# A sparse attention kernel: the spread rows are closed by GpSimd with one comparison of distances, in a new order of the work

## The diff under test

ScalarE now writes |2j + 1 - 2*prefix - n| for every place j (one Abs over the odd numbers), and GpSimd compares this distance with n, in place. Before, ScalarE wrote relu(j + 1 - prefix), and VectorE took the minimum of that and (j < prefix + n). `place_rows` makes the new bias behind its other two operations. All tables of positions are new, and with them the order in which every engine takes its steps; `FINISH_ORDER` changes too.

```diff
-FINISH_ORDER = [[0, 1, 2, 3, 4, 5, 6, 7, 8, 9, 10, 11, 12, -1, 13, 14],
-                [0, 1, 2, -1, 3, 4, 5, 6, 7, 8, 9, 10, 11, 12, 13, 14]]
-VECTOR_STEPS = 378
+FINISH_ORDER = [[0, 1, 2, 3, 4, 5, 6, 7, 8, 9, 10, 11, -1, 12, 13, 14],
+                [-1, 0, 1, 2, 3, 4, 5, 6, 7, 8, 9, 10, 11, 12, 13, 14]]
+VECTOR_STEPS = 363
...
-GATHERER_STEPS = 156
+GATHERER_STEPS = 171
...
+            def spread_rows(u):
+
+                pool.wait_ge(spread_opened, u + 1)
+                for i in range(2):
+                    width = (SHARED_FIRST[u], SHARED[u])[i] * P
+                    last = nc.gpsimd.tensor_scalar(mem["spread"][u][i][:, 0:width], mem["spread"][u][i][:, 0:width],
+                                                   mem["n"][u % 2][:, i:i + 1], None, ALU.is_lt)
+                last.then_inc(spread_ready, 1)
...
-                    last = nc.scalar.activation(mem["spread"][u][i][:, 0:width], mem["count_up"][:, 0:width], ACT.Relu,
+                    last = nc.scalar.activation(mem["spread"][u][i][:, 0:width], mem["odd"][:, 0:width], ACT.Abs,
                                                 bias=mem["from_place"][u % 2][:, i:i + 1], saturate=False)
...
-                nc.vector.tensor_scalar(mem["from_place"][u % 2], prefix, -1.0, 1.0, ALU.mult, ALU.add).then_inc(placed, 1)
                 nc.vector.tensor_tensor(reach, prefix, n, ALU.add).then_inc(placed, 1)
                 nc.vector.tensor_copy(mem["row_list"][u % 2][:, :, 17], prefix)
-
-            def spread_rows(u):
-
-                dve.wait_ge(placed, 2 * u + 2)
-                dve.wait_ge(spread_opened, u + 1)
-                for i in range(2):
-                    width = (SHARED_FIRST[u], SHARED[u])[i] * P
-                    last = nc.vector.scalar_tensor_tensor(mem["spread"][u][i][:, 0:width], mem["count_up"][:, 0:width],
-                                                          mem["reach"][:, 2 * u + i:2 * u + i + 1],
-                                                          mem["spread"][u][i][:, 0:width], ALU.is_lt, ALU.min)
-                last.then_inc(spread_ready, 1)
+                nc.vector.scalar_tensor_tensor(mem["from_place"][u % 2], prefix, -2.0, n, ALU.mult, ALU.subtract)\
+                    .then_inc(placed, 1)
...
-            nc.gpsimd.iota(mem["count_up"][:, :], pattern=[[1, MOST * P]], base=0, channel_multiplier=0,
+            nc.gpsimd.iota(mem["odd"][:, :], pattern=[[2, MOST * P]], base=1, channel_multiplier=0,
                            allow_small_or_imprecise_dtypes=True).then_inc(made, 1)
```

More of the change, by code:

```diff
@@ L102 @@
 HEAD2_ORDER = [1, 2, 3, 4, 5, 0, 6, 7]
-FINISH_ORDER = [[0, 1, 2, 3, 4, 5, 6, 7, 8, 9, 10, 11, 12, -1, 13, 14],
-                [0, 1, 2, -1, 3, 4, 5, 6, 7, 8, 9, 10, 11, 12, 13, 14]]
-VECTOR_STEPS = 378
+FINISH_ORDER = [[0, 1, 2, 3, 4, 5, 6, 7, 8, 9, 10, 11, -1, 12, 13, 14],
+                [-1, 0, 1, 2, 3, 4, 5, 6, 7, 8, 9, 10, 11, 12, 13, 14]]
+VECTOR_STEPS = 363
 VECTOR = {
     "moments1": (
-        0, 4, 7, 18),
+        0, 4, 10, 23),
     "logit_weights": (
@@ L113 @@
     "refine1": (
-        2, 6, 15, 26),
+        2, 6, 16, 27),
     "normalise": (
-        3, 12, 16, 24, 27, 28, 30, 38, 184, 198, 218, 231, 234, 237, 240, 242),
+        3, 7, 20, 21, 28, 31, 32, 37, 122, 150, 170, 200, 206, 220, 225, 227),
     "keep_values": (
-        8, 10, 19, 20, 23, 29, 31, 32, 34, 36, 37, 40, 41, 43, 44, 46),
+        8, 13, 14, 19, 25, 26, 29, 30, 35, 36, 39, 40, 41, 42, 43, 44),
     "keep_edges": (
-        9, 11, 13, 14, 17, 21, 22, 25),
+        9, 11, 12, 15, 17, 18, 22, 24),
@@ L121 @@
     "find_words": (
-        33, 45, 51, 56, 66, 79, 91, 104, 117, 130, 146, 158, 166, 175, 195),
+        33, 46, 52, 56, 62, 76, 90, 103, 115, 127, 139, 151, 161, 172, 188),
     "find_neighbours": (
-        35, 47, 53, 59, 71, 83, 96, 108, 126, 135, 150, 161, 172, 178, 200),
+        34, 47, 53, 57, 63, 77, 91, 104, 116, 129, 140, 152, 162, 173, 189),
     "place_rows": (
-        39, 52, 60, 73, 84, 95, 105, 118, 131, 144, 155, 165, 176, 189, 203),
-    "spread_rows": (
-        42, 54, 65, 78, 89, 97, 109, 124, 136, 148, 160, 167, 183, 194, 207),
+        38, 50, 55, 60, 74, 88, 99, 109, 121, 133, 144, 156, 167, 178, 192),
@@ L129 @@
     "split_s": (
-        48, 243),
+        45, 228),
+    "select": (
+        48, 54, 58, 70, 82, 94, 105, 118, 130, 141, 153, 163, 174, 187, 199),
     "finish": (
-        49, 244),
-    "select": (
-        50, 57, 67, 80, 92, 102, 114, 128, 140, 151, 162, 173, 186, 197, 211),
+        49, 229),
     "fill_row": (
-        55, 246),
+        51, 231),
     "edge_slopes": (
-        58, 69, 81, 94, 106, 115, 127, 139, 152, 164, 177, 187, 206, 208, 219, 258, 275, 290, 301, 308, 313, 322,
-        329, 335, 341, 347, 353, 359, 365, 371),
+        59, 64, 75, 87, 97, 107, 119, 131, 142, 155, 166, 177, 190, 205, 207, 244, 261, 275, 282, 287, 296, 304,
+        311, 320, 326, 332, 338, 344, 350, 356),
@@ L140 @@
     "mask": (
[5 rows of a table removed]
[5 rows of a table added]
     "divide": (
-        75, 90, 100, 110, 123, 137, 147, 159, 170, 182, 196, 201, 216, 217, 222, 226, 297, 298, 302, 317, 318, 321,
-        323, 330, 336, 342, 348, 354, 360, 366, 372, 376),
+        78, 92, 106, 117, 128, 138, 149, 158, 169, 176, 186, 197, 202, 204, 214, 219, 288, 294, 295, 302, 303, 310,
+        312, 318, 319, 327, 333, 339, 345, 351, 357, 361),
     "update": (
-        93, 107, 122, 125, 129, 149, 153, 163, 174, 185, 199, 204, 220, 224, 227, 230, 299, 300, 307, 319, 320, 324,
@@ L151 @@
-        328, 334, 340, 346, 352, 358, 364, 370, 375, 377),
+        86, 98, 113, 126, 132, 143, 154, 165, 183, 184, 191, 201, 213, 215, 217, 222, 293, 300, 301, 308, 309, 316,
+        317, 324, 325, 331, 337, 343, 349, 355, 360, 362),
     "moments2": (
-        138, 188, 202, 225, 229, 233, 236, 239),
+        114, 137, 157, 185, 198, 216, 221, 224),
     "refine2": (
-        141, 191, 205, 228, 232, 235, 238, 241),
+        120, 148, 168, 196, 203, 218, 223, 226),
     "edge_sums": (
-        245,),
+        230,),
@@ L158 @@
     "mask_dense": (
-        247, 248, 249, 250, 251, 252, 253, 254, 255, 256, 257, 259, 260, 267, 268, 269, 270, 271, 272, 273, 274,
-        276, 277, 283, 284, 285, 286, 287, 288, 289, 291, 292),
+        232, 233, 234, 235, 236, 237, 238, 239, 240, 241, 242, 243, 245, 246, 247, 248, 249, 250, 251, 252, 253,
+        254, 255, 256, 257, 258, 259, 260, 273, 274, 276, 277),
 }
@@ L164 @@
     "pack": (
[3 rows of a table removed]
[3 rows of a table added]
     "relu": (
-        3, 13, 17, 26, 30, 32, 36, 44, 199, 200, 217, 225, 229, 232, 238, 242),
+        3, 7, 21, 23, 30, 32, 37, 44, 169, 207, 214, 219, 225, 230, 239, 243),
     "keep_row": (
-        4, 235),
+        4, 233),
     "root1": (
-        0, 2, 7, 21),
+        0, 2, 11, 24),
     "root2": (
-        145, 193, 204, 219, 224, 226, 230, 234),
+        120, 141, 159, 185, 206, 222, 229, 234),
     "keep_edges": (
-        6, 9, 11, 12, 15, 16, 23, 24),
+        6, 8, 10, 12, 15, 16, 19, 20),
     "weigh": (
-        75, 86, 97, 107, 116, 126, 134, 146, 155, 166, 177, 189, 208, 210, 215, 291, 309, 310, 315, 318, 319, 328,
-        329, 332, 335, 338, 341, 344, 347, 350),
+        77, 83, 89, 99, 107, 115, 126, 136, 146, 157, 168, 177, 198, 211, 215, 308, 309, 310, 311, 312, 317, 322,
+        326, 332, 335, 338, 341, 344, 347, 350),
     "keep_values": (
-        201, 206, 207, 209, 220, 222, 227, 228, 231, 233, 236, 239, 243, 245, 247, 249),
+        213, 216, 217, 221, 223, 227, 228, 231, 232, 235, 236, 240, 244, 246, 248, 250),
     "spread_from": (
-        43, 65, 80, 91, 99, 106, 115, 128, 137, 149, 157, 165, 176, 194, 205),
+        43, 61, 69, 79, 90, 101, 109, 118, 129, 139, 148, 158, 171, 179, 201),
     "slope_dense": (
[3 rows of a table removed]
[3 rows of a table added]
     "weigh_dense": (
[3 rows of a table removed]
[3 rows of a table added]
     "elu_relu": (
-        92, 102, 110, 120, 130, 143, 151, 160, 170, 182, 197, 202, 211, 212, 216, 221, 311, 313, 316, 320, 322, 324,
-        326, 330, 333, 336, 339, 342, 345, 348, 351, 353),
+        94, 104, 114, 125, 132, 142, 150, 160, 170, 176, 186, 204, 208, 210, 218, 224, 313, 315, 316, 320, 321, 325,
+        328, 330, 331, 336, 339, 342, 345, 348, 351, 353),
     "elu_exp": (
-        93, 103, 111, 121, 131, 144, 152, 161, 171, 183, 198, 203, 213, 214, 218, 223, 312, 314, 317, 321, 323, 325,
-        327, 331, 334, 337, 340, 343, 346, 349, 352, 354),
+        95, 105, 116, 127, 133, 143, 151, 161, 172, 178, 187, 205, 209, 212, 220, 226, 314, 318, 319, 323, 324, 327,
+        329, 333, 334, 337, 340, 343, 346, 349, 352, 354),
 }
@@ L202 @@
     "turn_h": (
-        0, 11, 16, 26, 30, 34, 37, 43, 215, 219, 235, 241, 244, 246, 250, 252),
+        0, 4, 20, 25, 32, 36, 39, 47, 188, 221, 227, 235, 241, 244, 250, 252),
     "row": (
-        1, 248),
+        1, 247),
     "value": (
```

(41 more changed lines are left out.)

## The computation

```python
def layer(h, adj, W, a):
    Wh = h @ W
    a1, a2 = a[:128, 0], a[128:, 0]
    e = (Wh @ a1)[:, None] + (Wh @ a2)[None, :]
    e = jnp.where(e > 0, e, 0.2 * e)
    e = jnp.where(adj > 0, e, -9e15)
    return jax.nn.elu(jax.nn.softmax(e, axis=1) @ Wh)

def reference(x, adj, W0, a0, W1, a1):
    h = jnp.maximum(layernorm(x), 0.0)
    x = x + layer(h, adj, W0, a0)
    h = jnp.maximum(layernorm(x), 0.0)
    x = x + layer(h, adj, W1, a1)
    return x
```

## Where the time went without the edit

| what | value |
|---|---|
| time, median of 3 runs | 349.07 us |
| the profiled execution: its own time | 351.64 us |
| the profiled execution: its span | 350.0 us |
| busy share of the span: PE / DVE / ACT / POOL | 65% / 75% / 70% / 45% |
| GpSimd's 124 indirect DMAs | 124.1 us busy, 1001 ns each |
| GpSimd's 32 dense multiplies of 256 columns (two inputs, fp32) | 22.6 us busy, 728 ns each |
| ScalarE's 64 packs | 127.4 us busy, 1994 ns each |
| granted TensorE clock, mean | 0.913 |

### Its profile

The page is one execution under the profiler, slowest core; times in us unless marked ns, Lnnn a source line. Parts: engine busy times, 40 slices in busy tenths (PEclk is TensorE's granted clock), DMA queues, the critical chain, the costliest instruction groups (busy, mean ns, idle before and its releaser), DMA issues.

```text
span 350.0 us, 6269 instructions
## 1 busy us (share of the span) xinstructions
PE 227.1 (65%) x1874; PEld 198.2 (57%) x1874; DVE 261.7 (75%) x1174; ACT 244.8 (70%) x415; POOL 158.0 (45%) x244
## 2 busy tenths in 40 slices
PE   0476667666876768857659777654776768666653
PEld 0355556555765557746538566553666668655542
DVE  2899787974987885968676999999527667476864
ACT  1479999996998989979879993453899602032322
POOL 8300022178775444442214428500037877777760
PEclk9989999969699998999978999996968999988995
DMA  5999999999999999999999901401322223353431
GB/s 172 357 385 398 381 397 348 367 409 406 321 419 417 395 382 421 319 406 401 367 388 406 368 12 23 102 9 32 105 77 51 44 46 93 59 110 84 87 84 46
DMA packets 30818, 84.82 MB, mean 242 GB/s; under 512 B 3712, under 2 KB 20608, under 8 KB 22592
## 3 DMA queue, kind: packets, MB, share of 16 engines
q1 hardware_dynamic: 26816, 76.03, 56.8%
q0 software_dynamic: 3968, 8.39, 11.2%
HBM read 77.98 MB, written 6.42 MB: 241 GB/s over the span
## 4 chain that ended last, share of the span: by engine, by line
DMA 28%; ACT 20%; POOL 17%; issue 15%; DVE 10%; PE 4%; SPq 4%; POOLq 0%; ACTq 0%; DVEq 0%
DMA room<-in_adj 22%; POOL room L487 17%; ACT room L783 11%; DMA table<-room 4%; DMA room<-table,idx 3%; ACT d_room L810 2%; SPq L432 2%; ACT room L771 1%; PE psum L551 1%; DVE general_small L921 1%; ACT general_small L751 1%; PE psum L658 1%; ACT d_room L816 1%; DVE e_room L1122 1%; PE psum L530 1%
## 5 line engine op out<-in xcount | busy, mean ns | idle before, releaser
L487 POOL DMA_INDIRECT room<-table,idx x124 | 124.1, 1001 | 115.4 <-DVE idx L1087 44.2
L783 ACT ACTIVATE room<-room,minus_half 128x2048 fp8e4<-128x2048 int32 x64 | 127.4, 1994 | 16.0 <-DMA room<-in_adj 10.5
L589 PE MATMUL psum<-room,powers 128*128 128x256 fp8e4 x480 | 66.8, 286 | 44.3 <-ACT room L783 42.6
L589 PEld LDWEIGHTS psum<-room,powers 128*128 128x128 bf16 x480 | 44.8, 102 | 58.2 <-ACT room L783 25.1
L658 PE MATMUL psum<-room,e_room 128*128 128x132 f32 x416 | 60.7, 295 | 12.6 <-DVE e_room L1116 10.0
L658 PEld LDWEIGHTS psum<-room,e_room 128*128 128x128 f32 x416 | 55.1, 205 | 14.6 <-DVE e_room L1116 11.4
L498 POOL TENSOR_TENSOR d_room<-d_room,room 128x256 f32<-128x256 f32 x32 | 22.6, 728 | 65.4 <-ACT d_room L816 65.3
L798 ACT ACTIVATE weight<-weight 128x3 f32<-128x3 f32 (+4 forms) x30 | 6.0, 200 | 44.6 <-DVE weight L1105 44.6
L650 PE MATMUL psum<-layer,fill_part 128*128 128x132 f32 x120 | 22.6, 323 | 16.2 <-DVE h_buf L1141 15.7
L1122 DVE TENSOR_SCALAR e_room<-row_numbers,row_of,weight 128x256 f32<-128x256 f32 x84 | 31.9, 422 | 0.0
L650 PEld LDWEIGHTS psum<-layer,fill_part 128*128 128x128 f32 x120 | 18.3, 219 | 19.1 <-DVE h_buf L1141 18.1
(11 more groups left out here) (137 smaller groups left out, 433.7 us busy)
## 6 DMA issues: line engine op xcount, KB each, us to landing
room<-in_adj SPq DMA_DIRECT2D x64, 1024.0 KB, 9.1
table<-room SPq DMA_DIRECT2D x16, 264.0 KB, 5.5
x_sb<-in_x SPq DMA_DIRECT2D x8, 256.0 KB, 9.8
out_x<-x_sb SPq DMA_DIRECT2D x16, 128.0 KB, 2.2
room<-table,idx POOLq DMA_INDIRECT x124, 3.5
layer<-in_L_gnn_a SPq DMA_DIRECT2D x2, 128.0 KB, 7.4
layer<-in_L_gnn_W SPq DMA_DIRECT2D x2, 64.0 KB, 4.8
```

What stands on the lines that cost most here:

```text
L487: nc.gpsimd.indirect_dma_start(rows_of(layer, u, c), None, tables[layer][:, :], bass.IndirectOffsetOnAxis(ap=mem["idx"][:, e:e + 1], axis= ...
L589: last = nc.tensor.matmul(words(u, i), powers[:, s, :], of, start=(s == 0), stop=(s == PLANES - 1))
L783: nc.scalar.activation(packed[tile % PACK_RING][:, h * HALF:(h + 1) * HALF], adj_sb[m % ADJ_RING], ACT.Sign, bias=mem["minus_half"], accum ...
```

## On the chip

Run time went down by 3.0%.

The kernel takes 339.85 us (median of 10 runs, 337.14 to 343.74) against 349.89 us for the kernel before in the same runs. The ratio is 0.9697, with a 95% interval of 0.9646 to 0.9747. The forecast was 346.9 us with a range from 343.8 us: the direction was right, and the gain is more than four times as large as foretold (10.0 against 2.2 us). Medians are of all runs, and ratios of the fast ones alone (within 1.5% of the fastest of the same kernel), which in the last three experiments leaves five of the 13 runs of the kernel before (345.9 to 350.6 us, where the median of all is 352.5) and puts their ratios 0.5 to 1.4% above those of the medians.

A forecast was written before the change was run, and what follows sets the result against it. Adj's loading was taken to bound until about 205 us, VectorE mostly from 215 to 240, then GpSimd's gathers to about 335. From 349.07 us, 3.4 off and 0.6 plus 0.6 back gave 346.9, range 343.8 to 351.0.

The forecast's parts named there:

- 3.4 us off VectorE behind 201 us: Layer 1's preparation: the part of 17.3 us removed from VectorE (30 operations) lying behind 201 us, counted as gain.
- gives 1.2 us back: Against the 3.4 us: about 0.6 for the last pairs' handover to GpSimd, 0.6 for slowed VectorE steps.
- Vector work removed before 205 us: Layer 1's preparation follows adj's loading until about 205 us, so VectorE work removed there is mostly idle time gained.
- The price on GpSimd: GpSimd's new comparisons: 0.5 to 0.9 us each for 256 to 384 columns, some 17 to 23 us in all.
- VectorE slowed by GpSimd: New GpSimd operations may slow VectorE steps, as its dense multiplies do (0.17 to 0.55 us); 0.6 us back.
- The strongest way to the other side: GpSimd's fixed-order queue holds spreads; late lists delay the last three pairs 1 to 2 us; 353 us; slower by over 1%: 0.18.

The follow-up runs named there:

- the last three experiments: Weaving put into the old order: 350.03 us; weaving taken out of the kernel after: 351.39 us; new order, old closing on VectorE, old FINISH_ORDER: 343.82 us.

## Afterwards

### Why the prediction was right in direction and wrong in size

**Main cause: the new order of steps, which the forecast left out.** It was foretold that moving the closing of the spread rows from VectorE to GpSimd takes 3.4 us off VectorE behind 201 us and gives 1.2 us back, so 2.2 us in all, 346.9 us. The new positions, which the change brings for every engine, stood in that sum with nothing. Within the intervals they are the whole gain. The kernel before with only the new order, and its old closing on VectorE, took 342.25 us, ratio 0.971 (0.965 to 0.977); the complete change has 0.9697 (0.965 to 0.975). The move alone, in the old order and with GpSimd's closings at positions chosen by hand, took 365.78 us, ratio 1.040. The step that failed is thus the sum itself: it priced the operations that change and took the order in which all others stand as given. That the direction came out right is luck, since the relief of VectorE, from which it was forecast, is not what brought the gain.

**What the order does.** Layer 2's gathers can't start before its table is written, and the last step of VectorE on that way is the last normalise. It ended at 250.1 us before and at 241.3 us after, and the last table store follows 3.8 and 3.9 us behind. In the stretch from the last pack to there, VectorE has 40.4 us of work before and 33.3 us after. It is idle for only 2.5 and 1.9 us of it, so between these two kernels the work left over is what counts (read from one trace each). Behind layer 1's last update five normalise steps stood before (11.7 us to the last of them), and two after (4.5 us). With the layer norm, its turns and projections put back as late as they were, and all else as in the kernel after, the kernel took 351.39 us, ratio 1.011 (0.999 to 1.023): the gain is gone. The stretch from the last pack to the last normalise was then 13.1 us longer, by 7.0 us of VectorE's work and 6.1 us of its idle time, at a granted TensorE clock of 0.79 instead of 0.98. So this weaving of layer 2's preparation into the end of layer 1 is needed for it.

It isn't enough by itself. Nearly the same weaving (three normalise steps left behind the last update instead of two) put into the old order took 350.03 us, ratio 0.998 (0.990 to 1.007). The last table store came 2.8 us earlier there (251.1 us), against 8.7 in the kernel after. A smaller step, the layer norm of only two blocks moved in front of the last packs, brought 350.28 us (0.997) in the old order and, moved back in the new one, 341.11 us (0.972). So the gain hangs on the weaving and on the rest of the order together. What share the lists' steps have in it stays open. Exchanging the table of one engine alone was not tried.

**Vector work removed before 205 us was taken as mostly idle time gained.** That was half right in the old order. With the cheaper comparison kept on VectorE at the old positions, VectorE was busy 6.9 us less up to the last normalise. In the traces 3.5 of these us came back as idle time, and the last normalise came 3.4 us earlier, 2.8 of which were already there at the end of the last pack. The timed ratio was still 1.002 (0.998 to 1.006), since this kernel spends 2.2 us more outside the span of its instructions; the median span is 2.3 us shorter. VectorE's work before the last pack is thus not quite free: of the traces, leaving out that of the move in the old order, the three with 157 to 159 us of it end the last pack at 203.6 to 204.4 us, and the seven with 163 to 170 us at 206.0 to 207.2. The 3.4 us behind 201 us, taken for a sure gain, gave none in the time, and by the two traces the stretch behind the last pack shrank by 0.6 us only (42.9 to 42.3).

**The price on GpSimd was mis-sized.** 0.5 to 0.9 us were estimated for 256 to 384 columns, from a cast of 128 columns with 354 ns and a two-input multiply of 256 columns with 728 ns; measured are 925 and 1334 ns, and 34.1 us in all instead of 17 to 23. VectorE does the same comparison in 329 and 374 ns, 9.5 us in all. This size was wrong, but it isn't what made the forecast miss.

On this the Trainium skill, GPSIMD Engine Reference, section 4.1 (Engine selection), says that GpSimd takes about twice VectorE's time for two inputs and is roughly at line rate with one. If VectorE is taken as the measure, the traces here don't agree for this fp16 operation with one tensor input: 925 against 329 ns, and 1334 against 374 ns. The Trainium skill, VectorE: DVE Perf Modes, section "The perf-mode tier table", says that `tensor_scalar` on bf16 data in SBUF runs in the fastest of four modes. The traces agree for fp16: from 128 to 640 columns the single comparison grows by (380 - 250) / 512 = 0.25 ns a column, where the two-tensor operation of the kernel before grew by (879 - 350) / 512 = 1.0 ns. For 384 columns that is 374 instead of 754 ns.

**VectorE slowed by GpSimd.** It was foretold that small VectorE steps beside GpSimd's work would grow and take 0.6 us back. The mechanism shows, and over the whole of layer 1 it is far larger: VectorE is busy 197.6 us up to the last normalise with the comparison on GpSimd, and 197.6 us with the comparison on itself. In these two profiled executions all 9.5 us that GpSimd took over came back. Taking only groups of the same shape, VectorE's operations last 8.0 us longer, about 7 us of it in operations that overlap a comparison of GpSimd. But it shows where it costs little: behind the last pack, where the 0.6 us were foretold, VectorE's work is 33.3 us with the comparison on GpSimd, and 33.6 us besides its own comparison (34.0 - 0.4) with it on VectorE.

**The strongest way to the other side** was told as GpSimd's queue in fixed order, with late lists that delay gathers, at 353 us. In the old order it is what happens, at 365.78 us: the last index comes at 237.4 us instead of 226.6, and VectorE is idle 68.6 us instead of 47.1 up to the last normalise. The new order carries the move without that loss (0.9697, and 0.9642 with the comparison on VectorE), but gets nothing for it that can be measured in the time: inside the span the comparison on VectorE is even 2 us ahead (336.3 against 338.5 us, four and ten runs in different jobs).

### What to carry to other kernels

A change that moves an operation and brings new positions for all steps is two changes; price the order too. Where one engine is full behind the last load, count what work stands in that stretch and above all behind the last result that the next stage waits for, and weave the next stage's preparation in ahead of it. Before giving an elementwise step to GpSimd, try the cheaper form on VectorE: here it took 374 ns instead of 1334 for 384 columns, and by two traces GpSimd's work cost VectorE as much as it saved.

### What the runs showed of the hardware that was not expected

- GpSimd's fp16 comparison in place, with one tensor input, costs 631 ns for 128 columns and 1875 ns for 640, 2.4 ns for each further column; the same operation on VectorE costs 250 and 380 ns.
- A VectorE operation on 16 columns took 1.66 us beside three dense multiplies of GpSimd that took 1.83 us, where it takes 0.17 us elsewhere. It ended 0.04 us behind them.
- Both kernels with the single comparison on VectorE have 3.8 to 3.9 us between their span and their time in the profiled execution (339.1 and 342.91, 346.7 and 350.57), while the others have 1.4 to 1.7 us. What lies outside the span there stays open; it hides about 2 us of what the span shows.
